# A decoder layer in a software pipeline: normalisations on ScalarE, context laid out ahead, loop unrolled, new lists

### What does this kernel compute?

```python
x = x + attn(layernorm(x))       # rms_norm, 16 heads of 16, 4 KV heads, rope, softmax, s + s @ w_o
x = x + xattn(layernorm(x), ctx, ctx, mask)
#   Q = q @ Wq.T + bq; K = ctx @ Wk.T + bk; V = ctx @ Wv.T + bv      (inner width 1024)
#   e = where(mask == 0, -2**15, Q @ K.T / 32); y = softmax(e) @ V; y @ Wo.T + bo
x = x + ffn(layernorm(x))        # mx_quantize(x) @ mx_quantize(weight).T + bias
```

### What does the change do?

The loop goes and all 45 steps are written out; the carriers, VectorE and GpSimd instructions that took part of the waits in the loop, go too. The context comes from the host already transposed (as does Wo), so TensorE's transposes of both are gone. The product of context and N becomes one in high and low parts: ScalarE rounds the high part and GpSimd subtracts for the low part. Normalisations of x and x1 are made by ScalarE with a scale and a bias; VectorE negates the mean and GpSimd multiplies it by the root. Transposed a is copied by ScalarE. The mask: ScalarE writes fill + u to `em`, where u is now negated, and VectorE copies the scores over it from PSUM where the mask is set. The setup is cut into pieces that stand in the lists. All lists and the table of fills have a new order and new lags.

```diff
-LAGS = 10
+LAGS = 14
-FILLS = [("snT", 4, 0), ("trd", 7, 2), ("trc", 4, 1), ("G", 5, 3), ("wo", 4, 1), ("trx", 1, 3),
...
+FILLS = [("U", 9, 3), ("kv", 6, 0), ("pv1", 8, 2), ("pv0", 8, 3), ("q", 6, 2), ("mT0", 7, 3),
...
+    for t in range(UNITS + LAGS - 1):
         emit(Step(t, t))
-    with eng.Fori(0, (LAST - FIRST) // UNROLL) as i:
...
-            def transpose_context(v):
...
             def cross_values(v):
-                    pe.wait_ge(out["trc"], v.n + 1)
+                    pe.wait_ge(ctx_low, v.n + 1)
...
-                        last = product(bank("U")[:, b * D:(b + 1) * D],
-                                       lambda c: ctxT[:, v.mod % 2, c, b, :], lambda c: N[:, c, :])
+                        last = product_of_parts(bank("U")[:, b * D:(b + 1) * D],
+                                                lambda p, c: ctx_HL[:, v.mod % 2, p, c, b, :],
+                                                lambda p, c: N_HL[:, p, c, :])
...
             def step(t):
+                cross_values(t.back(9))
+                keys_values(t.back(6))
+                scores_for_max(t.back(7), 0)
+                weighted_values(t.back(8), 1)
+                weighted_values(t.back(8), 0)
+                queries(t.back(6))
+                transpose_max(t.back(7), 0)
+                transpose_x2(t.back(9))
+                transpose_out(t.back(8), 1)
+                transpose_out(t.back(8), 0)
+                scores(t.back(7), 0)
+                linear_layer(t.back(13), 0)
+                transpose_a(t.back(10))
+                transpose_s(t.back(8))
+                linear_layer(t.back(13), 1)
+                cross_queries(t.back(9))
...
+                scores_for_max(t.back(7), 1)
+                transpose_v(t.back(6))
+                output_layer(t.back(8))
+                cross_output(t.back(10))
+                transpose_max(t.back(7), 1)
...
+                transpose_x(t.back(5))
+                transpose_grid(t.back(12))
...
+                scores(t.back(7), 1)
...
+                cross_scores(t.back(9))
...
             def take_context(v):
                 if v.live():
-                    take(v, "trc", ctxT[:, v.mod % 2, :, :, :], ["e", "U"], 2)
+                    act.wait_ge(cx_in[v.mod], 4 * (v.n - v.mod) + 16)
+                    at_least(act, done["U"], v.n - 1)
+                    copy(ctx_HL[:, v.mod % 2, 0, :, :, :], ctxT[:, v.mod, :, :, :]).then_inc(ctx_high, 1)
...
-                        last = nc.scalar.activation(em[:, r, b, :], bank("e")[:, b * P:(b + 1) * P],
+                        last = nc.scalar.activation(em[:, r, b, :], fill[:, b * P:(b + 1) * P],
                                                     ACT.Identity, bias=u[:, r, b:b + 1])
-                    last.then_inc(out["e"], 1)
+                    last.then_inc(filled_done, 1)
...
+            def normalise(n, v, src, to):
+                r = v.mod % 2
+                act.wait_ge(shift_done[n], v.n + 1)
+                for b in range(PAIR):
+                    last = nc.scalar.activation(to[:, b, :], src[:, b, :], ACT.Identity,
+                                                bias=shift_col[:, n, r, b:b + 1], scale=rstd[:, n, r, b:b + 1])
+                last.then_inc(xn_done[n], 1)
...
+                if n in (0, 1):
+                    at_least(dve, shift_done[n], v.n - 1)
+                    V_.tensor_scalar(minus[:, n, r, :], mv[:, n, r, :, 0], -1.0, None, ALU.mult)\
+                        .then_inc(minus_done[n], 1)
...
+                    V_.copy_predicated(em[:, r, :, :], mask[:, r, :].rearrange("p (b t) -> p b t", b=PAIR),
+                                       bank("e")[:, 0:256].rearrange("p (b t) -> p b t", b=PAIR))\
+                        .then_inc(out["e"], 1)
...
+            def shift(v, n):
...
+                    G_.tensor_tensor(shift_col[:, n, r, :], minus[:, n, r, :], rstd[:, n, r, :],
+                                     ALU.mult).then_inc(shift_done[n], 1)
...
+            def low_context(v):
...
+                    G_.tensor_tensor(ctx_HL[:, v.mod % 2, 1, :, :, :], ctxT[:, v.mod, :, :, :],
+                                     ctx_HL[:, v.mod % 2, 0, :, :, :].bitcast(F32), ALU.subtract)\
+                        .then_inc(ctx_low, 1)
...
+        if name == "ctx_1024":
+            arr = arr.reshape(UNITS, PAIR, S, KC, P).transpose(0, 4, 3, 1, 2)
+        if name == "L0_xattn_Wo":
+            arr = arr.T
```

More of the change, by code:

```diff
@@ L81, in back, with steps @@
         return Step(self.n - k, self.mod - k)
-    def at(self, n):
-        return isinstance(self.n, int) and self.n == n
     def live(self):
-        return not isinstance(self.n, int) or 0 <= self.n < UNITS
+        return 0 <= self.n < UNITS
 def at_least(eng, sem, n):
-    if not isinstance(n, int) or n > 0:
+    if n > 0:
         eng.wait_ge(sem, n)
-def steps(eng, emit):
-    for t in range(FIRST):
-        emit(Step(t, t))
-    with eng.Fori(0, (LAST - FIRST) // UNROLL) as i:
-        for j in range(UNROLL):
-            emit(Step(i * UNROLL + (FIRST + j), FIRST + j))
-    for t in range(LAST, UNITS + LAGS - 1):
+def steps(emit):
+    for t in range(UNITS + LAGS - 1):
         emit(Step(t, t))
 def decoder_layer(nc, x_d, ctx_d, mask_d, wq_d, wk_d, wv_d, wo_d, g_d, Wq_d, bq_d, Wk_d, bk_d,
-                  Wv_d, bv_d, Wo_d, bo_d, fw_d, fb_d, const_d, out_d):
+                  Wv_d, bv_d, WoT_d, bo_d, fw_d, fb_d, const_d, out_d):
     with ExitStack() as stack:
@@ L155, in decoder_layer @@
         rstd = sb("rstd", [3, 2, PAIR])
+        minus = sb("minus", [3, 2, PAIR])
+        shift_col = sb("shift_col", [3, 2, PAIR])
         xn = sb("xn", [PAIR, D])
@@ L187, in decoder_layer @@
         y = sb("y", [2, PAIR, D])
[L191 to L210, removed]
+        place = sb("place", [2 * XC * D])
+        Wq, Wk = (place[:, k * XC * D:(k + 1) * XC * D].rearrange("p (j n) -> p j n", j=XC) for k in range(2))
+        prob = place[:].rearrange("p (b g v c q) -> p b g v c q", b=PAIR, g=GROUPS, v=2, c=2)
+        Wv, WoT = (sb(n, [XC, D]) for n in ("Wv", "WoT"))
+        u_part, G_part, y_part = (sb(n, [D]) for n in ("u_part", "G_part", "y_part"))
+        ones = sb("ones", [P])
+        u_0_part = sb("u_0_part", [1])
+        b_prod = sb("b_prod", [XC])
+        GT = sb("GT", [2, KC, PAIR, P])
+        U, x1, x1b, x2, xn2, xn3 = (sb(n, [2, PAIR, D]) for n in ("U", "x1", "x1b", "x2", "xn2", "xn3"))
         ps_s = stack.enter_context(nc.psum_tensor("ps_s", [P, GROUPS, 512], F32))
@@ L221, in decoder_layer @@
         xr_in = [sem(f"xr_in{r}") for r in range(4)]
-        cx_in = [sem(f"cx_in{r}") for r in range(2)]
+        cx_in = [sem(f"cx_in{r}") for r in range(4)]
         mask_in = [sem(f"mask_in{r}") for r in range(2)]
@@ L238, in decoder_layer @@
         rstd_done = [sem(f"rstd_done{i}") for i in range(3)]
+        minus_done = [sem(f"minus_done{i}") for i in range(3)]
+        shift_done = [sem(f"shift_done{i}") for i in range(3)]
         xn_done = [sem(f"xn_done{i}") for i in range(3)]
@@ L330, in step @@
             def step(t):
-                store_y(t.back(9))
+                load_mask(t.back(7))
+                copy_k(t.back(4))
+                load_context(t.back(4))
                 v = t
-                if v.live() and not (isinstance(v.n, int) and v.n < 2):
+                if 3 <= v.n < UNITS:
                     load_x(v)
[L335 to L339, removed]
+                store_y(t.back(11))
+                load_residual(t.back(5))
+            steps(step)
             for r in range(2):
@@ L346, in _, with product_of_weights, make_M, make_N @@
             mm, tr = nc.tensor.matmul, nc.tensor.transpose
[L348 to L359, removed]
+            def product_of_weights(to, a, w):
                 for c in range(KC):
                     for j in range(XC):
[L362 to L374, removed]
+                        last = mm(to[:, c * D:(c + 1) * D], a[:, j, c * P:(c + 1) * P], w[:, j, :],
+                                  start=(j == 0), stop=(j == XC - 1))
+                return last
+            def make_M():
+                pe.wait_ge(score_in, 16 * 2)
+                product_of_weights(ps_s[:, 0, :], Wq, Wk).then_inc(M_made, 1)
+            def make_N():
+                pe.wait_ge(value_in, 16 * 2)
+                product_of_weights(ps_s[:, 2, :], Wv, WoT).then_inc(N_made, 1)
+            def make_sums():
+                pe.wait_ge(set_pool, 5)
                 pe.wait_ge(row_sums, 2 * XC + 2)
-                mm(ps_s[:, 1, 0:D], ones, u_part, start=True, stop=True)
-                mm(ps_s[:, 1, D:D + 1], ones, u_0_part, start=True, stop=True)
+                mm(ps_s[:, 1, 0:D], ones[:], u_part[:], start=True, stop=True)
+                mm(ps_s[:, 1, D:D + 1], ones[:], u_0_part[:], start=True, stop=True)
                 for c in range(KC):
@@ L380, in weights, with make_y_sum, turn_weights @@
                               ones[:, 0:1], start=True, stop=True)
```

(233 more changed lines are left out.)

269 lines of the change are left out of this document (97 added, 172 removed), and 3 rows, old and new, of the table FILLS.

### What did one profiled run look like?

One profiled execution on the slowest core, in us unless ns is written; L12 is line 12 of the kernel. 1 busy time (PEld: TensorE's weight loads), 2 busy tenths in 40 slices (PEclk: granted clock), 3 DMA queues, 4 the chain that ended last, 5 costly groups with the idle time before them and its releaser, 6 DMA issues.

```text
span 787.3 us, 18880 instructions
## 1 busy us (share of the span) xinstructions
PE 723.4 (92%) x6686; PEld 583.1 (74%) x6686; DVE 709.6 (90%) x1859; ACT 379.6 (48%) x713; POOL 220.7 (28%) x256
## 2 busy tenths in 40 slices
PE   2867999999999999899998999899998999999974
PEld 2654777787878877688777877778786878887763
DVE  2755889999999999899998999989998999999894
ACT  1023455555555555455553555445553555555531
POOL 1100123223333322323332233222331332333342
PEclk9969999999999999999999999999999999999997
DMA  8211221122221211122221122122211211111001
GB/s 298 83 47 52 57 56 54 55 69 69 68 61 53 64 52 58 57 68 68 68 69 41 49 63 68 57 68 69 57 54 43 68 56 53 55 42 48 15 14 41
DMA packets 49381, 48.96 MB, mean 62 GB/s; under 512 B 4480, under 2 KB 46464, under 8 KB 48896
## 3 DMA queue, kind: packets, MB, share of 16 engines
q1 hardware_dynamic: 49280, 47.61, 20.5%
HBM read 35.01 MB, written 8.39 MB: 55 GB/s over the span
## 4 chain that ended last, share of the span: by engine, by line
DVE 46%; PE 32%; issue 17%; DMA 2%; ACT 1%; SPq 1%; DVEq 0%; POOL 0%; POOLq 0%; ACTq 0%
DVE stats L899 5%; DVE top L979 5%; PE ps_s L504 4%; PE ps_f L425 4%; PE ps_f L432 4%; PE ps_s L523 3%; PE ps_f L433 3%; PE ps_f L435 3%; DVE place_c L916 3%; DVE place_b L1089 3%; PE ps_f L418 3%; PE ps_f L540 3%; DVE u_prod L1025 3%; DVE em L1049 2%; DVE scale L814 2%
## 5 line engine op out<-in xcount | busy, mean ns | idle before, releaser
L735 ACT ACTIVATE place_a<-ps_s 128x2048 f32<-128x2048 f32 x64 | 120.3, 1879 | 100.9 <-PE ps_s L526 100.9
L979 DVE TENSOR_REDUCE top<-ps_s 128x16 f32<-128x2048 f32 x64 | 145.7, 2277 | 15.4 <-PE ps_s L504 14.6
L1205 POOL TENSOR_TENSOR rstd<-var,minus_half 128x2 f32<-128x2 f32 x96 | 66.1, 698 | 94.8 <-DVE var L909 74.6
L1222 POOL TENSOR_TENSOR place_c<-place_c,y_bias 128x512 f32<-128x512 f32 x32 | 40.7, 1272 | 160.3 <-DVE place_c L1003 160.3
L523 PE MATMUL ps_s<-qT,kT 32*128 32x256 f32 x1024 | 80.8, 400 | 1.4 <-ACT topT L653 1.4
L504 PE MATMUL ps_s<-kT,qT 32*128 32x256 f32 x1024 | 76.1, 412 | 5.4 <-ACT place_a L735 3.6
L1231 POOL TENSOR_TENSOR x2b<-place_b,f_bias 128x512 f32<-128x512 f32 x32 | 40.7, 1271 | 116.6 <-DVE place_b L1089 116.6
L653 ACT ACTIVATE topT<-ps_f 128x256 fp32r<-128x256 f32 x64 | 24.6, 384 | 92.3 <-PE ps_f L514 92.3
L504 PEld LDWEIGHTS ps_s<-kT,qT 32*128 32x128 f32 x1024 | 47.9, 190 | 23.6 <-issue 17.6
L540 PE MATMUL ps_f<-place_a,V 128*32 128x512 f32 x512 | 63.2, 612 | 0.0
L526 PE MATMUL ps_s<-topT,sel 32*128 32x256 f32 x512 | 61.9, 462 | 0.0
(11 more groups left out here) (150 smaller groups left out, 1968.3 us busy)
## 6 DMA issues: line engine op xcount, KB each, us to landing
x<-in_x SPq DMA_DIRECT2D x32, 256.0 KB, 2.9
xr<-in_x SPq DMA_DIRECT2D x32, 256.0 KB, 2.9
cx<-in_ctx SPq DMA_DIRECT2D x32, 256.0 KB, 2.7
out<-y SPq DMA_DIRECT2D x32, 256.0 KB, 2.2
kT<-kT SPq DMA_DIRECT2D x32, 128.0 KB, 2.2
mask<-in_mask_BxSxS_ik SPq DMA_DIRECT2D x32, 128.0 KB, 2.9
place_b<-in_L_xattn_Wo SPq DMA_DIRECT2D x1, 1024.0 KB, 7.6
place_a<-in_L_xattn_Wq SPq DMA_DIRECT2D x1, 1024.0 KB, 8.4
```

What stands on the lines that cost most here:

```text
L735: nc.scalar.activation(prob[:, b, :, :, :, :].rearrange("p g v c q -> p (g v c q)"), ps_s[:].rearrange("p g n -> p (g n)"), ACT.Exp, scale ...
L979: V_.tensor_reduce(heads, ps_s[:].rearrange("p g (c h k) -> p g c h k", c=2, h=2), AX_X, ALU.max).then_inc(max_done[b], 1)
L1205: G_.tensor_tensor(rstd[:, n, r, :], var[:, n, r, :], minus_half[:], ALU.pow)\
L1222: G_.tensor_tensor(x1b[:, r, :, :], x1[:, r, :, :], wide(y_bias[:].unsqueeze(1), [P, PAIR, D]), ALU.add)\
```

### How long did it take before?

| | |
|---|---|
| time, median of 3 | 787.31 us (787.21 to 791.23) |
| profiled execution: its time, its span | 789.07 us, 787.3 us |
| TensorE busy, granted clock | 723.4 us (92%), 0.978 |
| VectorE busy | 709.6 us (90%) |
| ScalarE, GpSimd busy | 379.6 us (48%), 220.7 us (28%) |
| 440 to 480 us: TensorE, VectorE, ScalarE, GpSimd busy | 39.70, 39.52, 22.15, 13.60 us |
| 740 to 787 us: TensorE, VectorE busy | 31.64, 33.41 us |
| normalisations of x, x1 and x2 on VectorE | 23.3, 23.1, 23.1 us |
| copy of transposed a, mask inversion, carriers on VectorE | 13.3, 9.0, 21.2 us |
| fill of the masked scores (copy_predicated) on VectorE | 26.3 us |
| TensorE waiting for "issue" | 12.2 us in 4 waits, longest 3.1 |

### What was predicted before the run?

The prediction took TensorE and VectorE together to bound the steady part, with TensorE lacking slack. From 787 us it took 33 for 32 shorter steps and 12 for the loop's boundaries, giving 742 us, range 727 to 758.

### What happened to the run time?

Run time went down by 7.9%.

The changed kernel takes 728.59 us (median of 4 runs, 727.62 to 728.91) against 789.27 us of the kernel before on the same chip. The ratio on record is 0.9209, with a 95% interval of 0.9154 to 0.9264; the quotient of these two medians, 0.923, lies in it. The profiled execution took 727.62 us, with a span of 725.8 us against 787.3 us.

A forecast was written before the change was run, and what follows sets the result against it.

The forecast's parts named there:

- its saving of a step: TensorE's work in each unit: 1.05 us less, a step of about 20.7 us; over 32 units 33 us.
- the loop: Loop boundaries: four visible ones cost 2.2 to 3.9 us over a plain step; removing them gives about 12 us.
- the ends: Setup and partly filled steps: a few us from dropping Wo's transposes, assumed eaten up by the deeper pipeline.
- TensorE has no slack and a gain needs work taken from it: Steady steps: TensorE's groups laid end to end by starts give about 21.7 us; VectorE must fall at least as far.
- TensorE's two savings: TensorE's list, per unit: context transposes gone, 0.65 us; context product with N from 1.82 to 1.42 us, 0.40 less.
- near 19.2 us, behind TensorE: VectorE's list: normalisations, copy of a, mask inversion and carriers go, two negations come; about 2.4 us less a step.
- The rival: Steady steps: new lists and longer normalisation chain make TensorE wait 1.8 us or more, about 800 us; slower given 0.04.

### Why the prediction came out too high

**The main cause.** The kernel before was bound by VectorE, at 21.70 us a step without the loop; the changed one is bound by TensorE, at 20.47 us. VectorE's list was cleared far enough that TensorE's shorter list became the limit. The span fell by 61.5 us. Of these 14.2 are the loop's (with the loop alone written out the span is 773.1 us instead of 787.3), 24 plain steps, some 1.23 us shorter each, give 29.6, and the two ends give the other 17.7. The forecast counted its saving of a step over all 32 units; counted so, the step gives 39 us where 33 were forecast, the loop 14 where 12 were, and 8 us are left for the ends, which were put at nothing. These 6, 2 and 8 us are the 16 us by which the gain came out larger.

**The step that failed: "TensorE has no slack and a gain needs work taken from it".** It was read from the starts of TensorE's groups, which laid end to end gave 21.7 us, the step. They always do: a distance of starts holds the work and any wait behind it, so one full turn adds up to the step whichever engine sets it. Nor does 39.70 of 40 us busy tell it, with VectorE at 39.52 beside it. The runs told it. With only TensorE's context transposes taken out of the written-out kernel, the step stayed at 21.70 us (773.7 us against 774.9). With only VectorE relieved, by the carriers and the copy of transposed a, it fell to 21.24 us (762.3 us) on an unchanged TensorE list. The trace of the kernel before had said so in two places. The chain that ended last had VectorE 46%, TensorE 32%. And TensorE did have slack: it waited 0.3 us for VectorE in 16 steps. Its timeline, and then its waits from 120 to 660 us:

```profile
467.05 0.63 PE L418 MATMUL ps_f<-const,cx 128*128 128x128 f32 x4 [0.30 <-DVE place_b L1089]
467.61 1.15 PE L504 MATMUL ps_s<-kT,qT 32*128 32x256 f32 x16
```

```profile
PE ps_f L418 <- DVE place_b L1089: 4.8, 16, 0.3
```

**TensorE's two savings.** Forecast were 0.65 us for the transposes, from their busy time, and 0.40 for the product with N, from another product of the same form. The starts show 0.56 for the transposes (467.05 to 467.61 us), and the product went from 1.82 to 1.51 us, so 0.31. The product is confirmed by itself: the changed kernel with the plain product steps 20.78 us instead of 20.47 and takes 738.0 us. Both sizes were a little too large. But they come off TensorE's real need, 21.24 us or less, and not off the step of 21.7: 21.24 - 0.87 = 20.37, and 20.47 was measured. Taking 1.05 from 21.7 gave 20.7. The two errors work against each other, 0.46 us or more in the base and 0.18 in the savings, so that 20.7 came as near as it did is luck.

**VectorE "near 19.2 us, behind TensorE".** This held, though by a different sum, and so in part by luck: VectorE is busy 36.54 of 40 us, or 18.7 us of a step, and four of its operations changed their lengths without being counted. The forecast asked that VectorE fall at least as far as TensorE and found that it does, but it sized the gain by TensorE's savings alone, though VectorE set the step. And the normalisations were not needed for it: with both of them and the copy of a put back on VectorE the step is 20.48 us, and the kernel takes 732.6 us.

**What the sum did not see: waits inside VectorE's instructions.** Some VectorE instructions whose inputs all lie in SBUF grow when they meet a GpSimd operation. In the kernel before, from 200 to 640 us, the product for u took 0.95 to 1.04 us beside GpSimd's xd and 0.41 us beside none. The scales, always beside GpSimd's bias addition there, took 0.66 to 0.87 us; in the changed kernel they meet none and take 0.17. The fill took 0.86 us beside GpSimd's quo and 0.44 beside none. Not every one grows: beside GpSimd's small power operation, the rounding to the grid (0.41 us, in the changed kernel) and the bias of the exponentials (0.17 us, in the kernel before) kept their lengths. Such time is counted as busy, so the table of waits shows none of it. The new lists set most of these pairs apart: over the execution 18.0 us less on the product for u, 18.1 on the scales and 11.8 on the fill, which also changed its form, against 16.3 more on the addition for u, which took on such a place. That this sets the time was shown for one of them, on the kernel without loop and context transposes: moving the product for u behind two operations that read PSUM, with no work changed, took the step from 21.70 to 21.15 us and the time from 773.7 to 760.1 us. How much of the changed kernel's gain comes from the new places, and how much from the carriers and the mask inversion that are gone, was not tested.

The Trainium skill, page "SBUF — State Buffer", section "Who interferes with whom", states that a VectorE instruction with two SBUF inputs contends with a GpSimd instruction that reads SBUF, and that one with at most one SBUF input outside the two-port modes does not. The trace agrees in both halves: 0.95 against 0.41 us for the product, and 0.68 us kept by an instruction with one input in PSUM beside the same GpSimd operation. Whether the scales and the addition for u, which have one tensor as input each, ran in such a mode no trace here shows.

**The loop, 12 us forecast, 14.2 measured in the span.** The turns were read right; in addition the shortest steps inside the loop are some 0.07 us longer than without it (21.77 against 21.70). Whether that is the loop's own carrier was not tested.

**The ends, put at nothing.** The forecast let the deeper pipeline eat up what the setup sheds, without working either out, and this is the largest part of the miss. The deeper pipeline did cost at the front: the first store into `y` comes at 161.4 us, where it came at 144.1 in the old kernel with the loop written out. It gave more back behind: after the 25th of 32 stores the last seven take 69.6 us instead of 104.5. That is 35.0 - 17.3 = 17.7 us, of which 9.8 are the saving of a step for the other eight units, if they are counted like the rest, and 8 are more than that. What causes these 8 us stays open. The transposes of Wo (2.7 us) are gone and the listed waits of TensorE before 120 us fell from 29.5 to 24.2 us, but TensorE's mean granted clock over these 120 us also differs (0.96 against 0.93), and no run took the ends alone.

**The rival**, that longer chains and new lists make TensorE wait 1.8 us a step, did not come: TensorE is busy 40.00 of 40 us, and the step is the shorter one.

### What carries over to other kernels?

When two engines are both near full, the lengths of one engine's groups cannot tell which of them binds, because a cycle of starts always adds up to the period. Look at who leads the chain that ended last and which engine waits for the other in every step, however briefly, and take a little work from each engine alone: the one that changes the step is the limit, and the other's saving is worth nothing until the first is cleared. Then look for instructions of one kind that take two lengths in the same list: the longer one may be waiting inside, and a different place in the list may be worth as much as moving work to another engine.

### What did the hardware show that was not expected?

A VectorE product of 128x256 with both inputs in SBUF took 0.95 us beside a GpSimd operation of 1.05 us and 0.41 us otherwise, while VectorE instructions with an input in PSUM kept their 0.67 to 0.68 us beside it. Even an operation on two elements a partition is hit: the addition for u went from 0.22 to 0.73 us on the mean when its place fell beside GpSimd's bias addition. The longer instruction ends just behind the GpSimd operation, 0.02 us for the addition for u (449.26 against 449.24 us in the changed kernel) and 0.28 us for the product for u (415.26 against 414.98 us in the kernel without loop and context transposes), so it looks held until that one is through. A turn of the four-step loop cost up to 3.9 us over a plain step, on a step of 21.8 us.
